# Splitting the large transfers between the conv groups of a MetaFormer block

## The diff under test

The next x is loaded in four parts with three groups served after each, and the x of image 2 moves from ahead of the first group loads to the stage of image 1. Each of q, k, v is stored to conv_in in two halves, with one group served after each half. Each of aggregated k, v, q is loaded in two halves with groups served between them; the q of the last image is loaded as two halves without groups. The counts that the other engines wait for grow with the number of transfers.

```diff
-            def load_image(b):
-                sp.dma_start(xin, x_chan[:, bass.ds(b, 1)].rearrange("c a h w -> c (a h w)")).then_inc(sm("x_in"), 16)
+            def load_image(b, i):
+                part = slice(i * TOK // PT, (i + 1) * TOK // PT)
+                sp.dma_start(xin[:, part], x_chan[:, b:b + 1].rearrange("c a h w -> c (a h w)")[:, part]).then_inc(sm("x_in"), 16)
...
-            def store_conv_in(b, kinds):
+            def store_conv_in(b, j, i):
+                half = slice(i * NPOS // 2, (i + 1) * NPOS // 2)
...
-                for j in kinds:
-                    sp.dma_start(conv_in[kind_rows(j), :, bass.ds(b * OG, OG)], qkv[:, j])\
-                        .then_inc(sm("conv_in_stored"), 16)
+                sp.dma_start(conv_in[kind_rows(j), half, b * OG:(b + 1) * OG], qkv[:, j, half])\
+                    .then_inc(sm("conv_in_stored"), 16)
...
-            def load_agg(b, kinds):
-                for j in kinds:
-                    sp.dma_start(agg[:, j], conv_out[kind_rows(j), :, bass.ds(b * AG, AG)])\
-                        .then_inc(sm("agg_kv_in" if j else "agg_q_in"), 16)
+            def load_agg(b, j, i):
+                half = slice(i * NPOS // 2, (i + 1) * NPOS // 2)
+                sp.dma_start(agg[:, j, half], conv_out[kind_rows(j), half, b * AG:(b + 1) * AG])\
+                    .then_inc(sm("agg_kv_in" if j else "agg_q_in"), 16)
+
+            def load_between(b, j, first, past):
+
+                mid = (first + past) // 2
+                load_agg(b, j, 0)
+                serve(first, mid)
+                load_agg(b, j, 1)
+                serve(mid, past)
...
-            next_image(1)
             sp.wait_ge(sm("band_stored"), 16 * 3)
...
-                if b > 1 and b + 1 < B:
+                early = 6 if b == B - 1 else 16
+                if b + 1 < B:
                     next_image(b)
-                early = 6 if b == B - 1 else 16
-                serve(first, first + early)
+                    for i in range(PT):
+                        load_image(b + 1, i)
+                        serve(first + 3 * i, first + 3 * i + 3)
+                    serve(first + 12, first + early)
+                else:
+                    serve(first, first + early)
                 for j in range(3):
-                    store_conv_in(b, (j,))
-                    serve(first + early + j, first + early + j + 1)
-                serve(first + early + 3, first + (PER_STAGE if b < B - 1 else 18))
+                    for i in range(2):
+                        store_conv_in(b, j, i)
+                        serve(first + early + 2 * j + i, first + early + 2 * j + i + 1)
+                serve(first + early + 6, first + (PER_STAGE if b < B - 1 else 18))
...
-            load_agg(0, (1,))
-            serve(at, at + 2)
-            load_agg(0, (2,))
-            serve(at + 2, at + 6)
-            load_agg(0, (0,))
-            serve(at + 6, (B - 1) * PER_STAGE)
+            load_between(0, 1, at, at + 4)
+            load_between(0, 2, at + 4, at + 8)
+            load_between(0, 0, at + 8, (B - 1) * PER_STAGE)
...
-                load_agg(b + 1, (1,))
-                serve(mid, mid + 2)
-                load_agg(b + 1, (2,))
+                load_between(b + 1, 1, mid, mid + 4)
+                load_between(b + 1, 2, mid + 4, mid + 8)
...
-                load_agg(b + 1, (0,))
                 if b < B - 2:
-                    serve(late, first + PER_STAGE + 2)
+                    load_between(b + 1, 0, late, first + PER_STAGE + 2)
+                else:
+                    load_agg(b + 1, 0, 0)
+                    load_agg(b + 1, 0, 1)
```

More of the change, by code:

```diff
@@ L41 @@
 STEP_OF_QKV = 4
+X_IN = 16 * PT
 PER_STAGE = 32
@@ L312, in _ @@
         def _(sp):
-            def load_image(b):
-                sp.dma_start(xin, x_chan[:, bass.ds(b, 1)].rearrange("c a h w -> c (a h w)")).then_inc(sm("x_in"), 16)
-            load_image(0)
+            def load_image(b, i):
+                part = slice(i * TOK // PT, (i + 1) * TOK // PT)
+                sp.dma_start(xin[:, part], x_chan[:, b:b + 1].rearrange("c a h w -> c (a h w)")[:, part]).then_inc(sm("x_in"), 16)
+            sp.dma_start(xin, x_chan[:, 0:1].rearrange("c a h w -> c (a h w)")).then_inc(sm("x_in"), 16)
             sp.dma_start(pw_turned, w_pw.rearrange("n i a b -> i (n a b)"), allow_slow_non_contiguous=True)\
@@ L355, in next_image, with whole_image @@
                 sp.wait_ge(sm("x1_filled"), b * NPOS + NPOS)
-                load_image(b + 1)
+            def whole_image(b):
+                for i in range(PT):
+                    load_image(b, i)
             next_image(0)
-            store_conv_in(0, range(3))
+            whole_image(1)
+            for j in range(3):
+                for i in range(2):
+                    store_conv_in(0, j, i)
             def window_rows(g):
@@ L391, in all_stored @@
                     sp.wait_ge(sm(f"aggr_stored{u}"), 16 * len(range(u, past, RING)))
-            next_image(1)
             sp.wait_ge(sm("band_stored"), 16 * 3)
-            sp.wait_ge(sm("conv_in_stored"), 16 * 3 * 2)
+            sp.wait_ge(sm("conv_in_stored"), 16 * 6 * 2)
             for g in range(RING):
@@ L411, in _ @@
             sp.wait_ge(sm("qr_ready"), B * NB)
-            sp.wait_ge(sm("conv_in_stored"), 16 * 3 * (B + 1))
+            sp.wait_ge(sm("conv_in_stored"), 16 * 6 * (B + 1))
             all_stored(GROUPS)
-            load_agg(0, (1,))
-            serve(at, at + 2)
-            load_agg(0, (2,))
-            serve(at + 2, at + 6)
-            load_agg(0, (0,))
-            serve(at + 6, (B - 1) * PER_STAGE)
+            load_between(0, 1, at, at + 4)
+            load_between(0, 2, at + 4, at + 8)
+            load_between(0, 0, at + 8, (B - 1) * PER_STAGE)
             for b in range(B - 1):
@@ L427, in _ @@
                 all_stored(kv_made)
-                load_agg(b + 1, (1,))
-                serve(mid, mid + 2)
-                load_agg(b + 1, (2,))
+                load_between(b + 1, 1, mid, mid + 4)
+                load_between(b + 1, 2, mid + 4, mid + 8)
                 late = max(first + 26, all_made)
-                serve(mid + 2, late)
+                serve(mid + 8, late)
                 pause(sp, sm("num_done1"), (b + 1) * UNITS)
                 all_stored(all_made)
-                load_agg(b + 1, (0,))
                 if b < B - 2:
-                    serve(late, first + PER_STAGE + 2)
+                    load_between(b + 1, 0, late, first + PER_STAGE + 2)
+                else:
+                    load_agg(b + 1, 0, 0)
+                    load_agg(b + 1, 0, 1)
             pause(sp, sm("kv_done1"), B * NB)
@@ L554, in _ @@
                                     pattern=[[DIM, HEADS], [0, DIM]], channel_multiplier=-1).then_inc(sm("const"), 1)
-            pool.sem_inc(sm("conv_in_stored"), 16 * 3)
+            pool.sem_inc(sm("conv_in_stored"), 16 * 6)
             for u in range(2):
@@ L563, in fill @@
             def fill(b):
-                pool.wait_ge(sm("x_in"), b * 16 + 16)
+                pool.wait_ge(sm("x_in"), b * X_IN + 16)
                 for pos in range(NPOS):
@@ L644, in ln_turn @@
             if n == 0:
-                pe.wait_ge(sm("x_in"), c * 16 + 16)
+                pe.wait_ge(sm("x_in"), c * X_IN + 16)
             if ln_bank(c, 0) == ln_bank(c, 1):
@@ L773, in attention_pe @@
             else:
-                pe.wait_ge(sm("agg_q_in"), b * 16 + 16)
+                pe.wait_ge(sm("agg_q_in"), b * 32 + 32)
                 convolve(3, 0)
@@ L876, in second_half_pe @@
             def second_half_pe(b, earlier, convolve):
-                pe.wait_ge(sm("agg_kv_in"), b * 32 + 32)
+                pe.wait_ge(sm("agg_kv_in"), b * 64 + 64)
                 def turn(n):
@@ L1113, in first_half_act @@
             def first_half_act(b, ahead, evacuate):
-                act.wait_ge(sm("conv_in_stored"), b * 48 + 48)
+                act.wait_ge(sm("conv_in_stored"), b * 96 + 96)
                 act.wait_ge(sm("halo_zeroed"), 1)
@@ L1341, in first_half_dve @@
             def first_half_dve(b, ahead, evacuate):
-                dve.wait_ge(sm("conv_in_stored"), b * 48 + 48)
+                dve.wait_ge(sm("conv_in_stored"), b * 96 + 96)
                 dve.wait_ge(sm("halo_zeroed"), 1)
```

## What the kernel has to compute

```python
qkv = _conv(x, w_qkv, 'VALID')
agg = _conv(qkv, w_dw, [(2, 2), (2, 2)], groups=w_dw.shape[0])
agg = _conv(agg, w_pw, 'VALID', groups=48)
ms = jnp.concatenate([qkv, agg], axis=1)
...
q = jax.nn.relu(t[..., 0:DIM])
k = jax.nn.relu(t[..., DIM:2 * DIM])
v = t[..., 2 * DIM:]
v = jnp.pad(v, ((0, 0), (0, 0), (0, 0), (0, 1)), constant_values=1.0)
kv = jnp.einsum('bhnd,bhne->bhde', k, v)
out = jnp.einsum('bhnd,bhde->bhne', q, kv)
out = out[..., :-1] / (out[..., -1:] + EPS)
...
x = x + _L0_conv_ref(_ln_c(x), ...)
t = _to_tokens(x)
t = t + _L0_ffn_ref(_ln_t(t), ...)
```

## Baseline

| | before |
|---|---|
| median of three runs | 1587.46 us |
| profiled execution, its own time | 1577.32 us |
| its span | 1575.4 us |
| TensorE busy, weight loads | 1304.8 us (83%), 1114.2 us (71%) |
| VectorE, ScalarE, GpSimd busy | 673.7, 602.4, 594.9 us |
| mean granted TensorE clock | 0.931 |
| DMA, mean over the span | 164 GB/s |
| share of TensorE in the chain that ended last | 63% |
| of the group products L844 in it | 19% |

### Profiler output for the unedited kernel

How to read it: one execution, slowest core, us unless ns; L and a number is a source line. 1 busy time by engine, 2 the same in 40 slices (tenths; PEclk the granted TensorE clock), 3 DMA queues, 4 the chain that set the end, 5 groups by cost and what they waited for, 6 DMA issues and landing times.

```text
span 1575.4 us, 29560 instructions
## 1 busy us (share of the span) xinstructions
PE 1304.8 (83%) x8185; PEld 1114.2 (71%) x8186; DVE 673.7 (43%) x1944; ACT 602.4 (38%) x1343; POOL 594.9 (38%) x660
## 2 busy tenths in 40 slices
PE   2787988897897998998999877278888889999844
PEld 2374877586676787886787765177877789999832
DVE  3464235223531314436436366633333334444466
ACT  2354324232432222433433435154554446666400
POOL 3522000200000000003754767757777776666600
PEclk9998999998999999999999989589999999999955
DMA  6553396449448957658768634333322233322299
GB/s 60 203 181 123 124 261 191 139 153 276 128 150 263 327 163 260 194 166 266 230 186 260 206 103 154 103 82 107 92 85 84 84 92 89 87 84 81 62 314 326
DMA packets 222324, 257.59 MB, mean 164 GB/s; under 512 B 28569, under 2 KB 186959, under 8 KB 220830
## 3 DMA queue, kind: packets, MB, share of 16 engines
q1 hardware_dynamic: 205342, 222.67, 46.9%
q0 software_dynamic: 16896, 33.86, 6.3%
HBM read 154.12 MB, written 103.61 MB: 164 GB/s over the span
## 4 chain that ended last, share of the span: by engine, by line
PE 63%; DMA 9%; DVE 8%; issue 7%; SPq 5%; POOL 4%; ACT 4%; POOLq 0%; DVEq 0%; ACTq 0%
PE ps L844 19%; PE ps L964 10%; PE ps L857 6%; PE ps L974 4%; PE ps L734 4%; DMA arena<-conv_in 4%; PE ps L750 4%; PE ps L768 3%; POOL expert_out L610 2%; SPq L368 2%; DMA arena<-expert_out 2%; PE ps L720 2%; PE ps L724 2%; DMA expert_out<-arena 2%; PE ps L903 2%
## 5 line engine op out<-in xcount | busy, mean ns | idle before, releaser
L597 POOL DMA_INDIRECT rows_dram<-arena x256 | 250.7, 979 | 559.6 <-DVE arena L1471 474.0
L844 PE MATMUL ps<-arena 128*128 128x256 f32 x1536 | 394.8, 392 | 48.7 <-DMA arena<-conv_in 44.0
L844 PEld LDWEIGHTS ps<-arena 128*128 128x128 f32 x1536 | 290.6, 201 | 100.6 <-DMA arena<-conv_in 50.1
L610 POOL DMA_INDIRECT expert_out<-arena x272 | 268.1, 985 | 116.1 <-issue 90.0
L964 PE MATMUL ps<-arena 128*128 128x128 f32 x2176 | 268.9, 277 | 0.0
L964 PEld LDWEIGHTS ps<-arena 128*128 128x128 f32 x2176 | 255.5, 193 | 1.6 <-issue 0.7
L1560 DVE TENSOR_TENSOR arena<-arena,ps 128x512 f32<-128x512 f32 x136 | 93.5, 688 | 243.3 <-ACT arena L1187 231.3
L1192 ACT COPY arena<-arena 128x512 f32 x272 | 168.2, 618 | 59.8 <-DVE arena L1547 27.0
L1187 ACT ACTIVATE arena<-ps 128x512 f32<-128x512 f32 x136 | 81.2, 597 | 177.1 <-PE ps L964 177.1
L974 PE MATMUL ps<-arena 128*128 x1088 | 144.0, 275 | 0.4 <-issue 0.4
L974 PEld LDWEIGHTS ps<-arena 128*128 128x128 f32 x1088 | 132.3, 192 | 0.6 <-issue 0.6
(11 more groups left out here) (162 smaller groups left out, 1616.1 us busy)
## 6 DMA issues: line engine op xcount, KB each, us to landing
arena<-windows SPq DMA_DIRECT2D x192, 256.0 KB, 3.2
conv_in<-arena SPq DMA_DIRECT2D x12, 2312.0 KB, 13.8
arena<-conv_in SPq DMA_DIRECT2D x192, 144.5 KB, 3.2
conv_out<-arena SPq DMA_DIRECT2D x192, 128.0 KB, 2.9
arena<-conv_out SPq DMA_DIRECT2D x12, 2048.0 KB, 9.7
arena<-rows_dram SPq DMA_DIRECT2D x272, 65.0 KB
arena<-expert_out SPq DMA_DIRECT2D x32, 512.0 KB, 5.3
arena<-in_x_dram SPq DMA_DIRECT2D x4, 2048.0 KB, 8.5
```

What stands on the lines that cost most here:

```text
L597: nc.gpsimd.indirect_dma_start(rows_dram[:, :], bass.IndirectOffsetOnAxis(ap=slot[:, b % 2, k, t:t + 1], axis=0), tokrows[:, b % 2, t], No ...
L610: nc.gpsimd.indirect_dma_start(expert_out[:, :], bass.IndirectOffsetOnAxis(ap=xrow[:, u, k, C:C + 1].bitcast(I32), axis=0), yr[:, u % YRIN ...
L844: product = nc.tensor.matmul(ps[:, g % 2, 0:AG], band[:, u, dy * PT * BW * 2 + dx:(dy + 1) * PT * BW * 2:2], grid[:, dy:dy + GA, dx:dx + G ...
```

## A guess before measuring

TensorE was taken to set the pace from 130 to 915 us, stopped for long only by patches not landed. Sum: 1587 - 26 - 8 + 3 = 1556 us, with 8 chances in 10 between 1535 and 1580 us.

## Measured

The kernel now needs 2.7% less time.

The changed kernel took 1546.01 us (median of four, 1544.79 to 1547.47) against 1587.49 us (four, 1583.13 to 1589.35): a ratio of 0.9734, 95% interval 0.9708 to 0.9760, or 41.5 us. The difference is the same both times, while both kernels were about 9.5 us quicker the second time. The execution of the kernel before that was profiled took 1577.32 us, nearer to the second occasion (1578.04 us) than to the first, so its trace is compared with that of the change on the second occasion, whose own time is 1533.52 us ("again" in what follows).

The account below looks back on a forecast made before the run.

Parts of the forecast that it names:

- TensorE sets the pace up to 915 us: From 130 to 915 us TensorE sets the pace, stopped for long only by patches not landed, 43.9 us together.
- 60% of 43.9 us of stops go, 26 us: First-half (30.2 us) and second-half stages (13.7 us): an estimated 60% of TensorE's waits for patches goes, 26 us.
- the way to a slower kernel: DMA burst: total demand counts, stops stay in more pieces, x adds a transfer; about 1596 us; slower given 0.07.
- about 8 us of half-speed products go with the stops: Products after TensorE's stops: four take 2.07 us instead of 1.03 us; about 8 us goes with the stops avoided.
- twice the groups among the large transfers: Six groups instead of three among stores, twice among k, v loads; four groups ahead bridge about half as long.
- 3 us are lost to later stores and to x in the stage of image 1: Later stores and x in the stage of image 1 add 3 us to the forecast time.

Follow-up runs that it names:

- the second occasion: The whole change unaltered, run once more beside the second set, against the kernel before: 1536.35 us against 1578.04 us, ratio 0.9751.

## Afterwards

### Why the prediction was right in its direction and range, and where its terms were off

The main cause of the 41.5 us is that a convolution group's loads no longer stand behind a whole large transfer of 2,048 or 2,312 KB, but behind half of one, with a group's loads after each half. TensorE's stops for a patch (the part of the image that a group multiplies) fell by 24.4 us (44.0 to 19.6 us). TensorE also ran less of its work at half clock (1.2 GHz): in the stages with groups the granted clock stood at 1.2 GHz for 20.5 us and not for 61.4 us, and the busy time for the same instructions fell by 20.8 us (1304.8 to 1284.0 us), about half of that difference. The two add up to 45.2 us, and the span fell by 43.7 us. Another trace of the same change, of a slower occasion, gives 20.4 and 13.6 us, so the size of each term is good to some us only. It takes both the halves and the groups between: with the transfers halved but both halves issued together the kernel took 1576.4 us against 1575.2 us, nothing; with whole transfers and as many groups between them as in the change 1561.6 us, 13.5 us less; with the halves and the groups between, for the stores and the aggregated loads, 1532.5 us against 1578.0 us, 45.5 us less.

Step by step. The prediction said:

- **That TensorE sets the pace up to 915 us, and that a stop removed there reaches the end.** This held. In the trace TensorE's first instruction of the expert stage starts 44.0 us earlier, and 43.7 us of this are left at the end.
- **That 60% of 43.9 us of stops go, 26 us.** 24.3 us went in the same stages, 55%. The total came out near by luck as much as by reading: no row gave the 60%, and the stops did not go evenly. In the second-half stages 13.7 us fell to 3.2 us. In the first-half stages, where three stores of 2,312 KB come in a row, 30.2 us fell only to 16.4 us: the DMA is full there in both kernels (busy share 0.96 before and 1.02 after, from 205 to 250 us, while q, k, v of image 1 are stored). So what the prediction named as the way to a slower kernel, that total demand keeps the stops and only cuts them in more pieces, is in part what happened in this burst; the 1596 us it put on that way rested on no row, and the kernel became faster all the same. In the burst the stops were 5.67 and 4.37 us and became 1.87, 1.40, 2.51 and 2.24 us.
- **That about 8 us of half-speed products go with the stops.** This is the term that was mis-sized: TensorE's busy time fell by 20.8 us (13.6 us in the other trace of the change). The prediction counted a few microseconds for each stop that is avoided, and nothing for one that only becomes shorter. It also read four slow instructions behind a stop as a group's four products; they are half a group, and the other half took 1.91 us instead of 1.03 us too. In the burst from 205 to 250 us, where the sum of the stops fell by 2.0 us only, the mean granted clock rose from 0.85 to 1.00, and the four matmul instructions after a stop took 1.14 us and not 2.07 us. With whole transfers and more groups between them the stops fell by 14.4 us in all, but single ones of up to 5.72 us stayed, the clock was at 1.2 GHz for 58.0 us of the group stages, and TensorE's busy time did not fall (1305.5 us). In the kernel before the granted clock falls to 0.5 within the stops of 5.67 and 4.37 us, at 230.4 and 240.6 us. The Trainium skill describes this gate in "TensorE: Matmul & The Clock Gate", section "Part 1: The HAM clock gate (the "warmup" mystery)": an idle array is throttled to 1.2 GHz, and activity releases it. The trace agrees: the fall comes while TensorE stands, and the doubled instruction time (2.07 us for four) stands right behind these two stops.
- **That twice the groups among the large transfers leave the four groups whose loads are issued ahead about half as long to bridge.** This names only half of the mechanism. More groups alone gave 13.5 us; the rest needs the smaller piece ahead of every group.
- **That 3 us are lost to later stores and to x in the stage of image 1.** This is neither shown nor excluded: with the next image x loaded in four parts the median was 3.8 us above that without (ratio 0.9751, 0.9720 to 0.9782, against 0.9732, 0.9695 to 0.9768), the intervals overlap, and the spans of the two traces differ by 0.5 us. The later stores were not measured by themselves.

So the forecast of 31 us of gain, 1556 us, fell 10 us short, with 1546.0 us measured. By the traces of the kernel before and of the change on its second occasion the clock's term alone is 12.8 us over its forecast (20.8 for 8 us), and the stops 1.6 us under theirs (24.4 for 26 us). The other trace of the change has the clock's term 5.6 us over and the stops 5.6 us under, but it shows only 30.3 us of the 41.5 us. That the shorter stops are the reason why the clock stayed up is read from these rows; no run held the stops fixed and changed the clock alone.

### What to carry to other kernels

Where small transfers that an engine waits for share a queue with large ones, look at the bytes that are issued ahead of each small one: halving a large transfer does nothing by itself (ratio 1.0002), and letting more small ones through between whole transfers a third (13.5 of some 42 us); put a small one behind every part. Do not judge TensorE's stops by their sum alone: count with them the work after them that runs at half clock, and read the granted clock for it. Here it gave 13.6 to 20.8 us beside the 20.4 to 24.4 us of the stops. Where stops became shorter and more, from 5.67 and 4.37 us to four of at most 2.51 us, the clock stayed up in that burst. Compare two traces only after setting the time of each beside the median of its runs, since here the first pair of traces showed 30.3 us of a 41.5 us difference.

### What was not expected of the hardware

The issue itself is held up behind large transfers. In the kernel before, SyncE's issuing of the load of a group's filter band (256 KB) next behind a store of q, k or v of image 1 took 0.53 us after the first store, 5.03 us after the second and 6.36 us after the third, so one such store ahead did not hold the issue up here; the hold-up came with the second and third, issued 6.0 and 15.1 us after the first, while such a store takes 13.8 us to land (the median):

```profile
212.50 0.53 SPq L368 DMA_DIRECT2D arena<-windows  x1
...
217.20 5.03 SPq L368 DMA_DIRECT2D arena<-windows  x1
```

With whole stores and more groups between it took up to 7.24 us, and behind the six halves of the change at most 3.44 us (4.37 us in its first trace).

Halving cost no bandwidth that can be seen: from 205 to 250 us the core's DMA moved 294 GB/s with transfers of 1,156 KB and 275 GB/s with transfers of 2,312 KB.
